# A two-layer graph network with experts: mean, norm and router's logits in one phase of groups of five tiles, and the experts' input rows zeroed from other phases

## The edit

`mean0_phase` or `attend1_phase`, `norms_phase` and the first part of `route_phase` become one `front_phase`, written out without loops, in which groups of five tiles pass through all steps; the rest of `route_phase` is `choose_phase`. In turn m VectorE does the mean of group m, the scales of group m-2, the add of group m-1, the logits of group m-3 and the statistics of group m-1. The norm itself moves from VectorE (with a copy on GpSimd) to ScalarE, one ACTIVATE per tile straight into XN. The experts' weights are loaded from `choose_phase` on. The zeros over `expert_in` are written by `clear_rows`, once per turn of the loops of `queries0_phase` (25 times 4 blocks of 128 rows of 257 numbers) and `mix1_phase` (25 times 5 blocks), at the end of each turn of SyncE's queue.

```diff
+def clear_rows(engine, g, i, steps):
+    engine.dma_start(flat(g.xe, i * (steps * P * XE), [steps * XE, P], [XE, steps], [1, XE]),
+                     cut(g.zrow, 0, [0, steps], [1, XE])).then_inc(g.s_zero, 16)
...
@@ queries0_phase
                         sp.dma_start(R[:, q, 0, :], flat(g.qT, q * P * NP + i * M, [NP, P], [1, M])).then_inc(s_l[q], 16)
+                    clear_rows(sp, g, i, 4)
@@ mix1_phase
                         sp.dma_start(XT[:, u, :], flat(g.xT, n * P * D, [D, P], [1, D])).then_inc(s_l[u], 16)
+                    clear_rows(sp, g, i, 5)
...
-                for _ in range(44):
+                for _ in range(64):
                     act.sem_inc(s_place, 1)
@@ graph1: zeroing of XN in fewer, longer pieces
-                for a in range(0, T // 2 * AW, 61):
-                    last = dve.memset(cut(g.XN, a, [1, min(61, T // 2 * AW - a)]), 0.0)
+                for a in range(0, T // 2 * AW, 88):
+                    last = dve.memset(cut(g.XN, a, [1, min(88, T // 2 * AW - a)]), 0.0)
@@ front_phase, VectorE
+                def add(m):
+                    if layer:
+                        dve.wait_ge(s_mn, m + 1)
+                        more = MN[:, m % 2, :]
+                    else:
+                        dve.wait_ge(s_mm, (m + 1) * G)
+                        more = pm[:, 0:G * D]
+                    x = cut(g.X, m * G * D, [1, G * D])
+                    dve.tensor_tensor(out=x, in0=more, in1=x, op=ALU.add).then_inc(s_add, 1)
...
+                for m in range(GROUPS + 3):
+                    if tiles(m):
+                        (mean1 if layer else mean0)(m)
+                    if tiles(m - 2):
+                        scales(m - 2)
+                    if tiles(m - 1):
+                        add(m - 1)
+                    if tiles(m - 3):
+                        logits(m - 3)
+                    if tiles(m - 1):
+                        stats(m - 1)
@@ front_phase, ScalarE
+                def normed(n):
+                    act.activation(cut(g.XN, n * RW, [1, D]), g.X[:, n, :], ACT.Identity, bias=NB[:, n:n + 1],
+                                   scale=cut(g.mv, 2 * n + 1, [1, 1])).then_inc(s_xn, 1)
...
+                for m in range(GROUPS + 2):
+                    last = tiles(m - 2)
+                    if last:
+                        a = (m - 2) * G
+                        act.wait_ge(s_mv, m - 1)
+                        act.activation(SD[:, a:a + G], cut(g.mv, 2 * a + 1, [2, G]), ACT.Sqrt, bias=g.eps[:, 0:1]
+                                       ).then_inc(s_sd, 1)
+                        act.wait_ge(s_nb, m - 1)
+                        for n in last[:AHEAD]:
+                            normed(n)
+                    for q in range(G):
+                        if not layer and tiles(m):
+                            mean_t(m * G + q)
+                        if last:
+                            rows_t(last[q])
+                            if q + AHEAD < G:
+                                normed(last[q + AHEAD])
@@ front_phase, TensorE
+                def mean_product(n):
+                    at = n % G * D
+                    pe.wait_ge(s_mt, n + 1)
+                    if n >= G:
+                        pe.wait_ge(s_add, n // G)
...
+                for m in range(GROUPS + 2):
+                    means, last = () if layer else tiles(m), tiles(m - 2)
+                    for q in range(G + 1):
+                        if means and q < G:
+                            mean_turned(means[q])
+                        if last and q < G:
+                            turned(last[q])
+                        if means and q:
+                            mean_product(means[q - 1])
+                        if last and q:
+                            routed(last[q - 1])
@@ route_phase becomes choose_phase
-                sp.wait_ge(s_z, 1)
-                for k in range(0, cfg.steps, 4):
-                    m = min(4, cfg.steps - k)
-                    sp.dma_start(flat(g.xe, k * P * XE, [m * XE, P], [1, m * XE]), g.zeros[:, 0:m * XE]).then_inc(g.s_zero, 16)
@@ sort_phase
-                pool.wait_ge(g.s_zero, 16 * -(-STEPS_E // 4))
+                pool.wait_ge(g.s_zero, 16 * (T // 2))
```

More of the change, by code:

```diff
@@ L160, in _ @@
                 dve.wait_ge(s_const, 1)
[L163 to L196, removed]
+XE = D + 1
+TRASH = 2 * P
+def clear_rows(engine, g, i, steps):
+    engine.dma_start(flat(g.xe, i * (steps * P * XE), [steps * XE, P], [XE, steps], [1, XE]),
+                     cut(g.zrow, 0, [0, steps], [1, XE])).then_inc(g.s_zero, 16)
 AGGS = 4
@@ L1318, in _ @@
                         pe.transpose(tp[:, k, 0:P], of[:, c, :], g.ident[:, :]).then_inc(s_tp, 1)
[L1320 to L1417, removed]
-                            n, v, t = i * (2 * G) + k + u, (k + u) // G, (k + u) % G
-                            pe.wait_ge(s_mn, done(i * 2 + v))
-                            pe.wait_ge(s_mt, done(n - 2))
-                            for c in (0, 1):
-                                last = pe.transpose(pt[:, u, c * P:(c + 1) * P],
-                                                    MN[:, v, t * D + c * P:t * D + (c + 1) * P], g.ident[:, :])
-                            last.then_inc(s_tp, 1)
-                        for u in (0, 1):
-                            n, v, t = i * (2 * G) + k + u, (k + u) // G, (k + u) % G
-                            pe.wait_ge(s_mt, done(n))
-                            pe.wait_ge(s_add, done(i * 2 + v - 1))
-                            for c in (0, 1):
-                                last = pe.matmul(pm[:, t, 0:D], MT[:, u, c * P:(c + 1) * P], W2[:, c, :],
-                                                 start=c == 0, stop=c == 1)
-                            last.then_inc(s_mm, 1)
@@ L1435, in attend1_phase @@
[L1435 to L1439, removed]
-        CN = held.enter_context(nc.sbuf_tensor(own(nc, "weights"), [P, T * H], F32))
-        MN = held.enter_context(nc.sbuf_tensor(own(nc, "mean"), [P, 2, G * D], F32))
-        with nc.Block() as block:
-            @block.vector
-            def _(dve):
-                dve.sem_inc(s_mn, 2)
-                dve.sem_inc(s_add, 2)
-                dve.tensor_scalar(out=CN[:, :], in0=cut(g.XN, HD, [HW1, T * H]), scalar1=1e-16, scalar2=None,
-                                  op0=ALU.add).then_inc(s_cnt, 1)
-                dve.wait_ge(s_cnt, 1)
-                dve.reciprocal(CN[:, :], CN[:, :]).then_inc(s_rec, 1)
-                dve.wait_ge(s_rec, 1)
-                with dve.Fori(0, T // G // 2) as i:
-                    for u in (0, 1):
-                        m = i * 2 + u
-                        dve.wait_ge(s_add, done(m - 2))
-                        dve.tensor_tensor(out=cut(MN, u * G * D, [HD, G * H], [1, HD]),
-                                          in0=cut(g.XN, m * G * AW, [HW1, G * H], [1, HD]),
-                                          in1=cut(CN, m * G * H, [1, G * H], [0, HD]), op=ALU.mult).then_inc(s_mn, 1)
-                    for u in (0, 1):
-                        m = i * 2 + u
-                        dve.wait_ge(s_mn, done(m))
-                        x = cut(g.X, m * G * D, [1, G * D])
-                        dve.tensor_tensor(out=x, in0=MN[:, u, :], in1=x, op=ALU.add).then_inc(s_add, 1)
-                dve.wait_ge(s_add, done(T // G - 1))
@@ L1467 @@
-XE = D + 1
-TRASH = 2 * P
 def expert_weights(sp, g, w, layer, cfg, fw):
@@ L1485, in expert_weights, with front_phase, sb, tiles @@
                      b2.rearrange("e d -> (e d)").partition_broadcast(1)).then_inc(g.s_ffw, 16)
-def route_phase(nc, g, w, layer, cfg, fw):
-    names = ["s_go", "s_xs", "s_keep", "s_xtp", "s_xt", "s_lp", "s_lg", "s_mx", "s_ix", "s_ef", "s_oh", "s_e", "s_sub",
-             "s_ex", "s_sum", "s_ri", "s_z"]
-    with phase(nc, names, ["s_w"]) as (held, sems):
-        (s_go, s_xs, s_keep, s_xtp, s_xt, s_lp, s_lg, s_mx, s_ix, s_ef, s_oh, s_e, s_sub, s_ex, s_sum, s_ri, s_z,
-         s_w) = sems
+def front_phase(nc, g, w, layer, cfg):
+    names = ["s_a", "s_b", "s_cnt", "s_rec", "s_mn", "s_tp", "s_mt", "s_mm", "s_add", "s_st", "s_mv", "s_sd", "s_rs",
+             "s_nb", "s_xn", "s_xtp", "s_xt", "s_lp", "s_lg"]
+    with phase(nc, names, ["s_w", "s_l0", "s_l1"]) as (held, sems):
+        (s_a, s_b, s_cnt, s_rec, s_mn, s_tp, s_mt, s_mm, s_add, s_st, s_mv, s_sd, s_rs, s_nb, s_xn, s_xtp, s_xt, s_lp,
+         s_lg, s_w, s_l0, s_l1) = sems
+        s_l = (s_l0, s_l1)
+        def sb(name, shape, dt=F32):
+            return held.enter_context(nc.sbuf_tensor(own(nc, name), shape, dt))
+        G = 5
+        GROUPS = T // G
+        NE = cfg.experts
+        RW = AW if layer else GW
+        WR = sb("w_router", [P, 2, NE])
+        BR = sb("b_router", [P, NE])
+        MN = sb("mean", [P, 2, G * D])
+        ST = sb("st", [P, G, 6])
+        SD = sb("sd", [P, T])
+        NB = sb("neg_mean", [P, T])
+        XT = sb("xt", [P, 2, D])
```

(260 more changed lines are left out.)

## The computation

```python
# layer 0: mean over neighbours, its product, residual, norm, router of 32 experts, one chosen
agg = segment_sum(xn[nbr], dst); cnt = segment_sum(ones, dst)
mean = agg / maximum(cnt, 1.0)[:, None]
x = x + xn @ W1.T + b1 + mean @ W2.T + b2 + mix0(xn)
xf = layernorm(x)                                   # (x - mean) / sqrt(var + eps)
logits = xf @ router_w.T + router_b;  idx = argmax(logits)
x = x + relu(relu(xf @ W1[idx] + b1[idx]) @ W2[idx] + b2[idx])
# layer 1: attention over edges, residual, norm, gate of 8 experts, the best two, weighted
x = x + out / (s + 1e-16) + mix1(xn)                # out, s: sums over a node's edges
xf = layernorm(x)
probs = softmax(xf @ gate_w + gate_b);  two best of eight experts, gelu between their products
```

## Baseline

| | us |
|---|---|
| median of 3 runs | 5144.15 (5142.29 to 5148.36) |
| the profiled execution | 5145.46 |
| its span in the profile | 5143.6 |
| PE busy | 3604.9 (70%) |
| DVE busy | 3373.5 (66%) |
| ACT busy | 1715.4 (33%) |
| POOL busy | 2911.4 (57%) |
| layer 0: mean0, norms, route up to the last logits | about 2146 to 2363 |
| layer 1: attend1, norms, route up to the last logits | about 4284 to 4413 |
| queries0 | about 1300 to 2137 |

### Its profile

One profiled execution on the slowest core, in us unless ns is written; L12 is line 12 of the kernel. 1 busy time (PEld: TensorE's weight loads), 2 busy tenths in 40 slices (PEclk: granted clock), 3 DMA queues, 4 the chain that ended last, 5 costly groups with the idle time before them and its releaser, 6 DMA issues. The chain is left out here.

```text
span 5143.6 us, 87297 instructions
## 1 busy us (share of the span) xinstructions
PE 3604.9 (70%) x14952; PEld 2261.5 (44%) x14955; DVE 3373.5 (66%) x9271; ACT 1715.4 (33%) x5344; POOL 2911.4 (57%) x2437
## 2 busy tenths in 40 slices
PE   0687677676899999653683897767766774329993
PEld 0344222222677777543472564434333332216662
DVE  4666567666899999664345565877777777315555
ACT  1344344344233233211001462666666662101110
POOL 1666588688788888503331236777777770442220
PEclk9899888788899999875556997786888776569996
DMA  8567677677676767753223213444444442322115
GB/s 289 101 122 128 110 117 114 98 117 103 102 106 104 103 102 105 157 145 118 87 92 124 73 33 93 117 118 117 117 120 118 118 117 83 143 96 63 63 61 170
DMA packets 419074, 574.26 MB, mean 112 GB/s; under 512 B 63941, under 2 KB 354076, under 8 KB 416533
## 3 DMA queue, kind: packets, MB, share of 16 engines
q0 software_dynamic: 185920, 285.92, 31.5%
q1 hardware_dynamic: 224350, 254.40, 16.4%
q10 hardware_dynamic: 8716, 33.03, 1.6%
HBM read 317.74 MB, written 256.22 MB: 112 GB/s over the span
## 5 line engine op out<-in xcount | busy, mean ns | idle before, releaser
L355 POOL DMA_INDIRECT agg<-rows,idx x880 | 1521.7, 1729 | 436.9 <-ACT rows L333 203.9
L2696 POOL DMA_INDIRECT ring<-projected,ix x832 | 816.1, 981 | 253.8 <-issue 232.7
L2986 PE MATMUL pa<-weighted,one_hot 128*128 128x264 f32 x1760 | 732.2, 537 | 289.4 <-DVE weighted L2828 274.1
L368 PE MATMUL pr<-XN,mt 128*128 x1760 | 659.3, 463 | 21.5 <-issue 0.5
L2986 PEld LDWEIGHTS pa<-weighted,one_hot 128*128 128x128 f32 x1760 | 364.9, 244 | 558.5 <-issue 262.2
L1848 POOL DMA_INDIRECT expert_out<-yo,row_i x190 | 184.5, 971 | 550.8 <-DVE row_i L1897 493.4
L339 ACT ACTIVATE mt<-pm 128x128 f32<-128x128 f32 x880 | 241.9, 275 | 757.5 <-PE pm L377 747.9
L333 ACT ACTIVATE rows<-pr 128x260 f32<-128x260 f32 x880 | 341.1, 388 | 296.9 <-PE pr L368 272.0
L2837 DVE TENSOR_TENSOR XN<-pa,XN 128x264 f32 x880 | 376.5, 428 | 64.2 <-PE pa L2986 35.3
L2828 DVE TENSOR_TENSOR weighted<-ring,step_weight 128x264 f32<-128x264 f32 x880 | 365.3, 420 | 79.2 <-issue 76.0
L1111 PE MATMUL py<-z,WS 128*128 128x256 f32 x1700 | 399.7, 379 | 0.8 <-DVE z L1016 0.8
(11 more groups left out here) (390 smaller groups left out, 6168.9 us busy)
## 6 DMA issues: line engine op xcount, KB each, us to landing
src_rows<-srows SPq DMA_DIRECT2D x110, 512.0 KB
agg<-WS ACTq DMA_DIRECT2D x16, 1625.0 KB, 27.4
agg_in<-agg SPq DMA_DIRECT2D x40, 650.0 KB, 7.0
xi<-expert_in SPq DMA_DIRECT2D x190, 128.5 KB, 2.1
expert_in<-zeros SPq DMA_DIRECT2D x47, 514.0 KB, 16.1
y_in<-expert_out SPq DMA_DIRECT2D x30, 640.0 KB, 5.9
agg<-rows,idx POOLq DMA_INDIRECT x880
ring<-projected,ix POOLq DMA_INDIRECT x832
```

What stands on the lines that cost most here:

```text
L355: pool.indirect_dma_start(out=self.g.agg[a][:, :], out_offset=bass.IndirectOffsetOnAxis(ap=self.IDX[:, h, j:j + 1], axis=0), in_=self.R[:, ...
L368: pe.matmul(self.pr[:, j % 2, 0:GW], self.MT[:, j % 4, :], cut(self.g.XN, at * GW, [1, GW]), start=True, stop=True).then_inc(self.s_r, 1)
L2696: pool.indirect_dma_start(out=cut(RG, (b * U + j) * XW, [1, XW]), out_offset=None, in_=flat(g.xp, 0, [XW, NP], [1, XW]), in_offset=bass.In ...
L2986: pe.matmul(pa[:, j % 4, 0:AW], OH[:, j % 4, :], PR[:, j % 4, :], start=True, stop=True).then_inc(s_pa, 1)
```

## On the chip

New time over old: 0.982, so faster.

| | before | after |
|---|---|---|
| median, us | 5146.25 (5142.29 to 5148.46) | 5053.26 (5046.38 to 5059.89) |
| ratio to before | | 0.982, 95% interval 0.9808 to 0.9833 |
| the profiled execution; its span | 5145.46; 5143.6 | 5046.38; 5044.2 |
| layer 0, first partial sums asked for to the first step behind the last logits | 2146.9 to 2363.1: 216.2 | 2175.4 to 2308.8: 133.4 |
| layer 1, first division to the end of the last logits | 4285.3 to 4412.9: 127.6 | 4230.8 to 4310.7: 79.9 |

The kernel is 1.8% faster. By the two traces the joined fronts gave 82.8 and 47.7 us, 130.5 together; queries0 took 33.7 us back, and mix1, whose loop got 25 writes of 642.5 KB, took nothing. The remaining 2.6 us of the 99.4 us between the two spans are gained over all other stretches together.

The account below looks back on a forecast made before the run. It took VectorE and TensorE working in turn to bound the fronts, and joined, 13 us per group in layer 0 and TensorE at half clock in layer 1: 5144 - 62 - 41 + 8 = 5049 us, range 5018 to 5092.

Parts of the forecast that it names:

- The direction and the total: Whole kernel: 5049 us from 5144; faster by over 0.2% at 0.94, within 0.2% at 0.02, slower at 0.04.
- Layer 0's front: Layer 0, mean to logits: 13 us per group, 130 us plus 12 and 13; 155 for 217, gain 62.
- Layer 1's front: Layer 1, to logits: TensorE's 67 us from 13 us in, 8 us of gaps; 88 for 129, gain 41.
- Nothing back from the zeros where they leave: Route phase: removing the zeros gains nothing, since the scatter's idle time ended with its row numbers, not with zeros.
- The zeros' price where they go: Loops of queries0 and mix1: 41 us of transfer in queries0 spread over 837 us; 8 us charged for both.
- The named way to the other side: queries0: zeros delay loads and scatters; 5 us in each of 25 turns, 125 us, kernel about 5174 us.

## Review

### Why the total came out as predicted, and its terms did not

The main cause of the outcome is overlap between the mean half and the norm half of each layer's front, that is the stretch from the mean over the router's logits. With the same instructions kept in the same groups, but the norm half started only after all means, the kernel took 5149.11 us, against 5053.26 us with the overlap and 5143.79 us for the kernel before, measured beside it. In layer 0 the overlap came with a faster clock of TensorE, without which it could not have brought as much.

- **The direction and the total.** Forecast 5049 us, measured 5053.26. The terms were -62, -41 and +8 us; the traces show -83, -48 and +34. The gain of the fronts was put 28 us too low and the cost of moving the zeros 26 us too low. The two errors nearly cancelled, so that the total came within 4 us is luck; the direction is not.
- **Layer 0's front.** The prediction took 13 us per group of five tiles, with TensorE at a clock of 0.8 and held back in each turn by the one product buffer. That step missed. A turn took 10.3 us: VectorE's own work, busy 84.3 of 91 us, while TensorE ran at a granted clock of 0.98, that is at its upper level (2.4 GHz), and had the product ready at every add but the first and the last, which waited 0.5 and 1.1 us. Start and end of the front took 30.4 us together, not 25. Before, the mean stretch had a clock of 0.79 and the router's 0.50. Fed with both kinds of work in turn, TensorE's 600 instructions took 98.8 us rather than 142.4, and with the overlap taken away again 139.1, more than the whole joined front of 133.4 us. Part of the gain is thus clock, which the prediction had taken as given; why the clock rose is not shown. In the Trainium skill, TensorE: Matmul & The Clock Gate, Part 1, says that the throttled state is the default and that activity releases it; the joined stretch agrees, at 0.98. Two others do not bear it out: with the halves of layer 0 apart, the second stayed at 0.51 with TensorE busy 66.0 of 73 us, and layer 1's front at 0.50 with 65.5 of some 68 us.
- **Layer 1's front.** The prediction let TensorE start 13 us in and gave it 67 us at half clock and 8 us of gaps. It started 12 us in (4243.0 less 4230.8), and the gaps came to almost nothing: ten groups of 6.77 us are 67.7 us for 65.5 us of work. The mechanism was right, the gaps were oversized. The clock stayed at 0.50, as the prediction had it. VectorE's work stood beside TensorE's here too, and with the overlap taken away the front took 122.1 us and not 79.9.
- **Nothing back from the zeros where they leave.** Right. With the zeros moved and nothing else changed, layer 0's stretch of norms and router products still held 67.7 us of TensorE's work at 0.50, and layer 1's front took 127.4 us, 127.6 before.
- **The zeros' price where they go.** The mechanism named, competition in a loop with hardly any slack, was right; the step that failed is its size, 8 us charged from "41 us of transfer spread over 837 us". Moved alone they cost 28.5 us, and in the changed kernel queries0, the loop that got layer 0's writes, grew from 804.0 to 837.7 us; with the writes taken out of it, it took 807.6 us. The prediction sized it from the average DMA share, 0.69, and not from who waits: each scatter waits until the one four steps before it, into the same sum, has landed, and the longest such wait grew from 0.8 to 3.0 us. In the Trainium skill, DMA: Bandwidth & Descriptors, "Issuing engines are not separate DMA queues", says that transfers started by different engines end up on the same 16 DMA engines and interleave there; the traces agree so far as SyncE's writes did hold up GpSimd's scatters, as these waits show. The same charge held mix1 too, which paid nothing: 178.4 us before, 178.2 after. There DMA share was 0.12, and no step of the loop waits for a scatter.
- **The named way to the other side**, that queries0 might grow by 5 us in each of its 25 turns and make the kernel slower, had the kind of delay right and not its size: it was 34 us over 25 turns, 1.3 us each, and the kernel became faster.

What stays open is what of the writes delays the scatters. Halving the number of packets at the same bytes halved the DMA time added but left the loop 26 us longer than before, against 28 to 34 us with all packets. Open too is what raised TensorE's clock in layer 0's joined front, and how much of that front's gain hangs on it.

### What to carry to other kernels

Stages that one engine each fills can be worth more joined than the sum of their idle times says, since TensorE may also get its upper clock there, as in layer 0 (0.98) and not in layer 1 (0.50); so sum each engine's work per group, TensorE's at both clocks, and let the largest sum set the pace. Moving transfers into an earlier loop is not free because its mean DMA share is under 1: look for chains there that wait for a landing, as the scatters of queries0 do and no step of mix1 does. A queue that is given a long run of writes at the end of a phase can hold its issuing engine, and with it every engine that has to meet it: here 25 writes held SyncE for 60 us and the others for 19.

### What the runs showed of the hardware

- A burst of 25 writes of 514 KB in pieces of 1028 bytes held SyncE's queue for 59.96 us, some 2.4 us per issue where the same issue took 0.56 us in queries0, and moved 212 GB/s at a DMA share of 1.10 in its last 19 us, where nothing else ran; the route stretch of layer 1 before, zeros in runs of 4112 bytes and weights together, moved 319 GB/s at 0.89.
- TensorE was granted 0.50 throughout router stretches in which it was busy 67.7 of 71 us, and 0.98 in layer 0's joined front, where it was busy 79.4 of 91 us. What told the two apart was not tried.
- ScalarE went back and forth between the square root and its copies and norms 20 times in the two fronts; the only table load there stands ahead of layer 1's first square root (1.28 us). The norm of a tile took 592 ns on ScalarE, and 414 ns on VectorE before.
